# Position-row norms from one product of the squared table with shifted tokens, and the first two head groups side by side

### What is the reference?

```python
seq_mask = seq_inputs != 0
length = seq_mask.sum(1, keepdims=True)
coo = jnp.arange(T)[None, :] * seq_mask
pe = emb_table[(length - coo) * seq_mask]             # B x T x H, position rows
A_in = rel / norm                                     # same token, at or before, not 0
nrm = jnp.sqrt(jnp.sum(pe * pe, axis=1, keepdims=True))   # B x 1 x H, over the tokens
pe = pe / jnp.maximum(nrm, EPS)
h_n = jnp.einsum('bth,oh->bto', pe, W_in)
h = jnp.einsum('bji,bjh->bih', A_in, h_n) + b_oah
...
h = h + relu_attention(layernorm(h))
h = h + head_attention_and_ffn(layernorm(h))
```

### What was edited?

Token graph: the squares of the rows and their sums leave the rounds. In their place the norms of all batches come from one product ahead of the rounds. `placed` (batches by 256 table rows) holds each batch's nonzero tokens moved right by its offset; the move is made bit by bit, POOL splitting the offset into its eight bits and DVE doing one step of two operations for each bit. PE turns `placed`, DVE squares the table (`rows2`), and PE adds the product of the two to that of the zero tokens with the square of row 0. ACT makes the power -0.5 of all norms at once, by a logarithm and an exponential, ahead of its first scaling; POOL has no work in the rounds. Head attention: the second group's turn and keys use banks 6 and 7 and are issued right behind those of the first, and the halves of the queries alternate between the two pairs of banks.

```diff
--- before.py
+++ after.py
@@ -137,22 +137,23 @@
         id_t = sb("a_id_t", [T, B])
         off_t = sb("a_off_t", [T, B])
         key_t = sb("a_key_t", [T, B])
-        seen_t = sb("a_seen_t", [T, B])
+        placed = sb("a_placed", [B, 2, 2 * T])
+        bit = sb("a_bit", [B, 4, 8])
+        placed_t = sb("a_placed_t", [T, 2, B])
+        rows2 = sb("a_rows2", [T, 2, H])
         emb0 = sb("a_emb0", [1, H])
         sq0 = sb("a_sq0", [1, 2 * H])
-        base = sb("a_base", [128, B // 2])
+        inv = sb("a_inv", [128, B // 2])
         w_in = sb("a_w_in", [128, 128])
         b_oah = sb("a_b_oah", [128, H])
         pe_rows = sb("a_pe_rows", [T, 4, GB, H + 1])
         id_rows = sb("a_id_rows", [128, 4, GB, T], I32)
         rel = sb("a_rel", [T, 4, GB, T])
-        sq = sb("a_sq", [T, 4, GB, H])
         rn = sb("a_rn", [T, 2, GB, 2])
         agg = sb("a_agg", [T, 2, GB, H])
-        inv = sb("a_inv", [128, 4, 4])
         xt = sb("a_xt", [128, 2, 2, T])
-        S = signals(nc, ctx, "a", "ids consts weights zeroed ones idf seen count row row_i id_t off_t key_t seen_t "
-                    "sq0 base ps_count ps_id ps_base pe_in0 pe_in1 pe_in2 pe_in3 row_in0 row_in1 row_in2 row_in3 rel sq ps_agg ps_nrm rn rn1 agg inv0 inv1 inv "
+        S = signals(nc, ctx, "a", "ids consts weights zeroed ones idf seen count row row_i id_t off_t key_t "
+                    "sq0 table rows2 clear bit taken rest half placed ps_placed placed_t ps_sums sums logs ps_count ps_id pe_in0 pe_in1 pe_in2 pe_in3 row_in0 row_in1 row_in2 row_in3 rel ps_agg rn rn1 agg inv "
                     "ps_xt xt ps_h h stats")
         table = ins["table"]
 
@@ -167,7 +168,6 @@
                 return
 
             at_least(eng, S["ps_agg"], g - 3)
-            at_least(eng, S["sq"], g - 3)
             eng.dma_start(id_rows[:, s, :, :], ins["x"][bass.ds(g * GB, GB), :].rearrange("(o b) t -> o b t", o=1)
                           .to_broadcast([128, GB, T])).then_inc(S[f"row_in{s}"], 16)
             for q in range(GB):
@@ -180,6 +180,7 @@
                 sp.dma_start(ids[:], ins["x"]).then_inc(S["ids"], 16)
                 sp.dma_start(cst[:], ins["consts"]).then_inc(S["consts"], 16)
                 sp.dma_start(emb0[:], ins["table"][128:129, :]).then_inc(S["weights"], 16)
+                sp.dma_start(rows2[:], ins["table"].rearrange("(c j) h -> j c h", c=2)).then_inc(S["table"], 16)
                 sp.dma_start(b_oah[:], ins["b_oah"].to_broadcast([128, H])).then_inc(S["weights"], 16)
                 sp.wait_ge(S["zeroed"], 1)
                 sp.dma_start(w_in[0:H, 0:H], ins["W_in_t"]).then_inc(S["weights"], 16)
@@ -197,11 +198,18 @@
                 for u in range(4):
                     pool.memset(pe_rows[:, u, :, H:H + 1], 1.0).then_inc(S["ones"], 1)
 
-                def roots(it, g, u, s):
-                    pool.wait_ge(S["inv0"], g + 1)
-                    pool.tensor_tensor(inv[:, s, 2:4], inv[:, s, 0:2], cst[:, C_NHALF:C_NHALF + 1].to_broadcast([128, 2]), ALU.pow).then_inc(S["inv"], 1)
-
-                rounds_out(NG // 2, [(1, roots)])
+                pool.wait_ge(S["count"], 2)
+                for k in range(7, -1, -1):
+                    d = cnt[:, 1:2] if k == 7 else bit[:, 2, k + 1:k + 2]
+                    if k < 7:
+                        pool.wait_ge(S["rest"], 7 - k)
+                    for j, op in enumerate((ALU.is_ge, ALU.is_lt)):
+                        pool.tensor_scalar(bit[:, j, k:k + 1], d, float(1 << k), None, op).then_inc(S["bit"], 1)
+                    if k:
+                        pool.wait_ge(S["bit"], 2 * (8 - k))
+                        pool.tensor_scalar(bit[:, 3, k:k + 1], bit[:, 0, k:k + 1], -float(1 << k), None, ALU.mult).then_inc(S["taken"], 1)
+                        pool.wait_ge(S["taken"], 8 - k)
+                        pool.tensor_tensor(bit[:, 2, k:k + 1], bit[:, 3, k:k + 1], d, ALU.add).then_inc(S["rest"], 1)
 
             @block.vector
             def _(dve):
@@ -210,6 +218,8 @@
                 dve.wait_ge(S["idf"], 1)
 
                 dve.tensor_scalar(seen[:], idf[:], 0.0, None, ALU.not_equal).then_inc(S["seen"], 1)
+                dve.memset(placed[:, 0, T:2 * T], 0.0).then_inc(S["clear"], 1)
+                dve.tensor_scalar(placed[:, 0, 0:T], idf[:], 0.0, None, ALU.not_equal).then_inc(S["clear"], 1)
                 dve.wait_ge(S["seen"], 1)
                 dve.tensor_reduce(cnt[:, 0:1], seen[:], X, ALU.add).then_inc(S["count"], 1)
                 dve.wait_ge(S["count"], 1)
@@ -223,17 +233,30 @@
                 dve.wait_ge(S["id_t"], 1)
 
                 dve.tensor_scalar(off_t[:], id_t[:], 0.0, -0.5, ALU.is_equal, ALU.mult).then_inc(S["off_t"], 1)
-                dve.tensor_scalar(seen_t[:], id_t[:], 0.0, None, ALU.not_equal).then_inc(S["seen_t"], 1)
                 dve.wait_ge(S["off_t"], 1)
                 dve.tensor_tensor(key_t[:], id_t[:], off_t[:], ALU.add).then_inc(S["key_t"], 1)
                 dve.wait_ge(S["weights"], 64)
                 for k in range(2):
                     dve.tensor_tensor(sq0[0:1, k * H:(k + 1) * H], emb0[:], emb0[:], ALU.mult).then_inc(S["sq0"], 1)
-                dve.wait_ge(S["ps_base"], 1)
-                dve.tensor_copy(base[:], ps[2][:, 0:B // 2]).then_inc(S["base"], 1)
-                dve.wait_ge(S["base"], 1)
+                dve.wait_ge(S["table"], 16)
+                dve.tensor_tensor(rows2[:], rows2[:], rows2[:], ALU.mult).then_inc(S["rows2"], 1)
+
+
+                dve.wait_ge(S["clear"], 2)
+                for i in range(8):
+                    k = 7 - i
+                    x, y, n = placed[:, i % 2], placed[:, 1 - i % 2], 1 << k
+                    dve.wait_ge(S["bit"], 2 * (i + 1))
+                    if i:
+                        dve.wait_ge(S["placed"], i)
+                    dve.tensor_scalar(y, x, bit[:, 1, k:k + 1], None, ALU.mult).then_inc(S["half"], 1)
+                    dve.wait_ge(S["half"], i + 1)
+                    dve.scalar_tensor_tensor(y[:, n:2 * T], x[:, 0:2 * T - n], bit[:, 0, k:k + 1], y[:, n:2 * T], ALU.mult, ALU.add).then_inc(S["placed"], 1)
+                dve.wait_ge(S["ps_placed"], 1)
+                dve.tensor_copy(placed_t[:].rearrange("p c b -> p (c b)"), ps[2][:, 0:2 * B]).then_inc(S["placed_t"], 1)
+                dve.wait_ge(S["ps_sums"], 1)
+                dve.tensor_scalar(inv[:], ps[3][:, 0:B // 2], 1e-24, None, ALU.max).then_inc(S["sums"], 1)
                 dve.wait_ge(S["key_t"], 1)
-                dve.wait_ge(S["seen_t"], 1)
                 dve.wait_ge(S["consts"], 16)
                 W.vector_a(dve)
                 W.vector_b(dve)
@@ -247,13 +270,6 @@
                             rel[:, s, q, :], id_rows[:, s, q, :], key_t[:, bass.ds(g * GB + q, 1)],
                             cst[:, C_KEEP_JI:C_KEEP_JI + T], ALU.is_equal, ALU.mult)
                     ins_.then_inc(S["rel"], 1)
-                    dve.wait_ge(S[f"pe_in{s}"], 16 * GB * nth(it, s))
-                    at_least(dve, S["ps_nrm"], g - 3)
-                    for q in range(GB):
-                        ins_ = dve.scalar_tensor_tensor(
-                            sq[:, s, q, :], pe_rows[:, s, q, 0:H], seen_t[:, bass.ds(g * GB + q, 1)],
-                            pe_rows[:, s, q, 0:H], ALU.mult, ALU.mult)
-                    ins_.then_inc(S["sq"], 1)
 
                 def mean(it, g, u, s):
                     a = ps[u][:, 0:GB * 66].rearrange("p (b c) -> p b c", b=GB)
@@ -266,13 +282,6 @@
                     dve.tensor_tensor(agg[:, u, :, :], a[:, :, 0:H],
                                       rn[:, u, :, 1:2].to_broadcast([T, GB, H]), ALU.mult).then_inc(S["agg"], 1)
 
-                    dve.wait_ge(S["ps_nrm"], g + 1)
-                    at_least(dve, S["xt"], g - 3)
-                    for p in range(2):
-                        ins_ = dve.tensor_scalar(inv[:, s, p:p + 1], ps[2 + u][:, p:p + 1], base[:, bass.ds(2 * g + p, 1)], 1e-24,
-                                                 ALU.add, ALU.max)
-                    ins_.then_inc(S["inv0"], 1)
-
                 def store(it, g, u, s):
                     dve.wait_ge(S["ps_h"], g + 1)
                     dve.tensor_tensor(H_all[:, bass.ds(g * GB, GB), :],
@@ -295,13 +304,21 @@
                 act.wait_ge(S["row_i"], 1)
                 act.wait_ge(S["ones"], 4)
 
+                def inverse():
+                    act.wait_ge(S["sums"], 1)
+                    act.activation(inv[:], inv[:], ACT.Ln).then_inc(S["logs"], 1)
+                    act.wait_ge(S["logs"], 1)
+                    act.activation(inv[:], inv[:], ACT.Exp, scale=-0.5).then_inc(S["inv"], 1)
+
                 def turned(it, g, u, s):
+                    if isinstance(it, int) and g == 0:
+                        inverse()
                     act.wait_ge(S["ps_xt"], g + 1)
-                    act.wait_ge(S["inv"], g + 1)
+                    act.wait_ge(S["inv"], 1)
                     at_least(act, S["ps_h"], g - 1)
```

(77 more changed lines are left out.)

### What did one profiled run look like?

The page is one execution under the profiler, slowest core; times in us unless marked ns, Lnnn a source line. Parts: engine busy times, 40 slices in busy tenths (PEclk is TensorE's granted clock), DMA queues, the critical chain, the costliest instruction groups (busy, mean ns, idle before and its releaser), DMA issues.

```text
span 1065.8 us, 25338 instructions
## 1 busy us (share of the span) xinstructions
PE 980.7 (92%) x8958; PEld 641.9 (60%) x8958; DVE 840.3 (79%) x2654; ACT 519.9 (49%) x946; POOL 261.0 (24%) x340
## 2 busy tenths in 40 slices
PE   4898979995799999999999999999999999968885
PEld 4898869994355555555555555555555555425554
DVE  3899989996377888888888888888888887736875
ACT  0111134452255655655665555565555656536663
POOL 0121210002004223322422332232232233242443
PEclk9956669996599999999999999999999999979998
DMA  3333300000000000000000000000000000000112
GB/s 105 111 97 102 106 4 2 1 2 10 11 19 17 14 14 22 13 14 22 14 13 14 22 14 13 23 13 13 16 20 13 14 22 14 3 1 21 40 49 52
DMA packets 52583, 29.02 MB, mean 27 GB/s; under 512 B 41682, under 2 KB 44130, under 8 KB 52466
## 3 DMA queue, kind: packets, MB, share of 16 engines
q1 hardware_dynamic: 39922, 20.76, 7.8%
q10 hardware_dynamic: 12544, 6.71, 2.3%
HBM read 13.80 MB, written 4.19 MB: 17 GB/s over the span
## 4 chain that ended last, share of the span: by engine, by line
PE 67%; DVE 3%; issue 2%; POOL 2%; ACT 1%; SPq 0%; DMA 0%; POOLq 0%; ACTq 0%
PE bank L1022 13%; PE bank L1034 12%; PE bank L1041 10%; PE bank L1010 9%; PE bank L996 7%; PE bank L1026 3%; PE bank L1011 3%; PE bank L978 2%; POOL c_qk L1206 2%; PE bank L986 2%; PE bank L1340 2%; PE bank L1354 1%; PE bank L1333 1%; DVE c_qk L1226 1%; PE bank L971 1%
## 5 line engine op out<-in xcount | busy, mean ns | idle before, releaser
L920 ACT ACTIVATE c_p<-bank 128x1024 f32<-128x1024 f32 x256 | 248.2, 1021 | 251.8 <-PE bank L1026 251.8
L774 DVE TENSOR_REDUCE c_nmax<-bank 128x4 f32<-128x512 f32 (+3 forms) x512 | 226.5, 485 | 61.5 <-PE bank L1011 59.5
L714 POOL TENSOR_TENSOR c_oz<-c_oz,c_gs 128x256 f32<-128x256 f32 x128 | 78.2, 642 | 496.7 <-DVE c_gs L816 496.7
L1022 PE MATMUL bank<-c_qk 32*128 32x512 f32 x1024 | 146.9, 643 | 0.4 <-DMA c_qk<-c_nmax_t 0.4
L1010 PE MATMUL bank<-c_kbd,c_qk 128*128 128x512 bf16 (+3 forms) x512 | 140.5, 315 | 1.2 <-DVE c_nmax L774 0.6
L1034 PE MATMUL bank<-c_p,c_v 128*32 128x512 f32 x1024 | 136.4, 604 | 4.0 <-ACT c_p L920 3.9
L1041 PE MATMUL bank<-w_sel,c_om 128*128 128x84 f32 x1024 | 137.4, 277 | 0.8 <-DVE c_om L783 0.8
L1041 PEld LDWEIGHTS bank<-w_sel,c_om 128*128 128x128 f32 x1024 | 124.1, 191 | 18.1 <-DVE c_om L783 1.7
L1022 PEld LDWEIGHTS bank<-c_qk 32*128 32x128 f32 x1024 | 40.2, 183 | 107.2 <-ACT c_qk L906 50.3
L783 DVE TENSOR_TENSOR c_om<-bank,c_live 128x512 f32<-128x512 f32 x128 | 88.2, 689 | 18.5 <-PE bank L1034 12.1
L906 ACT ACTIVATE c_qk<-bank,w_b_q 128x512 f32<-128x512 f32 x128 | 80.9, 683 | 36.2 <-PE bank L996 36.2
(11 more groups left out here) (176 smaller groups left out, 1574.2 us busy)
## 6 DMA issues: line engine op xcount, KB each, us to landing
c_kbd<-c_qk SPq DMA_DIRECT2D x128, 64.0 KB, 2.0
a_id_rows<-in_x SPq DMA_DIRECT2D x16, 256.0 KB, 3.3
a_id_rows<-in_x ACTq DMA_DIRECT2D x16, 256.0 KB, 3.4
c_qk<-c_nmax_t SPq DMA_DIRECT2D x256, 4.0 KB
out_h<-c_qk SPq DMA_DIRECT2D x16, 256.0 KB, 2.6
a_pe_rows<-in_table SPq DMA_DIRECT2D x64, 32.0 KB, 2.4
a_pe_rows<-in_table ACTq DMA_DIRECT2D x64, 32.0 KB, 2.2
cst<-in_consts SPq DMA_DIRECT2D x1, 642.0 KB, 4.3
```

Of the source, the lines that this page charges most:

```text
L774: i = dve.tensor_reduce(nmax[:, u, b // 2, :, b % 2, a], MB[(3 * b + j) % 2][:, at:at + NH * w] .rearrange("p (n w) -> p n w", n=NH), X, A ...
L920: act.activation(P[:, b % 2, 2 * h:2 * h + 2, :].rearrange("p n c -> p (n c)"), banks[:, 2 * h * 512:(2 * h + 2) * 512], ACT.Exp).then_inc ...
L1022: pe.matmul(ps[n], K[r, q, b, :], Q[r, q, b, :], start=True, stop=False, skip_group_check=True)
```

### How fast was the old version?

| | before |
|---|---|
| median of 3 runs | 1068.56 us (1066.96 to 1070.91) |
| profiled execution, its own time | 1067.72 us |
| span of its profile | 1065.8 us, 25338 instructions |
| busy PE / DVE / ACT / POOL | 980.7 / 840.3 / 519.9 / 261.0 us |

### What was predicted before the run?

DVE and PE were taken to hold the token graph's rounds together, with ACT as the next limit. 1068.6 - 17 (rounds) + 4 (front) - 5 (head attention) = 1050.6 us, forecast as 1050, range 1040 to 1060 at 8 in 10.

### Faster or slower?

New time over old: 0.9768, so faster.

The changed kernel takes 1045.2 us (median of 4, 1044.38 to 1045.49) where the kernel before took 1069.74 us in the same series (median of 4, 1066.96 to 1073.26): the ratio is 0.9768, with a 95% interval of 0.9736 to 0.9799. The forecast of 1050 us, range 1040 to 1060, holds the time.

What follows compares the result with a forecast made beforehand.

Steps and rivals of the forecast that it cites:

- The rounds: Token graph: a pair of groups takes 6.3 us, 1.3 us less, over 13 or 14 rounds: -17 us.
- ACT as the next limit: Token graph: without squares and sums, ACT's starting transfers and scaling two groups limits a pair to 6.3 us.
- joint holders of the rounds: Token graph: DVE and PE together hold the steady rounds, 7.6 us per pair, neither idle before the removed rows.
- The front: Before the token graph: weight products wait for eight shift steps, 6 to 7 us, partly beside loads: +4 us.
- The start of the head attention: Head attention's first 20 us: side by side, most of PE's 5.15 us of waits goes: -5 us.
- The other side: Transfers and semaphore loops hold rounds at 7.6 us, POOL-DVE bit chain costs 12 us: about 1076 us; slower 0.04.

### Why the prediction came near, and which terms were mis-sized

The main cause of the measured outcome is that the token graph's rounds became shorter: a pair of groups takes 6.24 us instead of 7.75 us, and with the filling and draining of the pipeline that stage fell from 126.1 to 102.5 us. Most of it is work that left DVE: with the squares alone put back on DVE a pair took 7.28 us (1063.2 us for the kernel), with the sums alone put back on PE 6.68 us (1056.1 us). The prediction's direction and range were right, 1050 us against 1045.2 us, but all three of its terms were too small, by 6.6, 6.1 and 4.4 us. That the sum came near was luck: the second is a cost, and its error took back half of the other two.

1. **The rounds: -17 us forecast, -23.6 us measured.** The step "7.6 us per pair become 6.3, with ACT as the next limit" was nearly exact in its number: 7.75 became 6.24, 19.6 us over the 13 rounds from ACT's first scaling to its fourteenth. What was left out was the end: from the fourteenth scaling to the end of the stage it took 14.8 us before and 11.1 us after, and DVE's busy time in it fell from 13.85 to 10.38 us. That is another 3.7 us. The forecast took DVE and PE as joint holders of the rounds. Per pair the runs give 1.04 us for DVE's squares and 0.44 us for PE's sums, together 1.48 of the 1.51 us. These are not shares that add up over the stage: with the squares alone back it took 121.0 us, with the sums alone 114.2 us, 18.5 and 11.7 us more than the 102.5 us of the changed kernel, together more than the 23.6 us saved; either of them alone made the end 16 us long. The additions of the base on DVE and the powers on POOL, which the change also took out of the rounds, were put back by no run, so that their part stays open.

2. **Why DVE weighs more.** In 80 us of the kernel before, 21 groups cost DVE 18.2 us for squares and PE 17.7 us for sums, about 1.7 us per pair each. But PE's next operation waits for the mean that DVE makes behind the squares. The forecast read that neither engine had idle time before the rows that the change takes out; that left out 1.8 us of DVE's waits for rows before its squares, and PE's waits for the mean, 7.9 us of those 80 us:

```profile
PE bank L351 <- DVE a_agg L266: 7.9, 7, 2.5
```

   (Waits of the kernel before: total us, times, longest.) With the squares back, PE waited 11.5 us of 80 for the mean, and in the changed kernel not at all. The granted clock of the 80 us was 0.68 before, 0.73 after and 0.57 with the squares back; whether the lower clock cost time there is not shown.

3. **The new limit.** In the changed kernel ACT starts one group's transfers and scales two groups in every round, and its timeline fills the round: 1.14 us of scaling, 0.34 us for starting the ids, 0.8 us for loading an offset, 3.7 to 3.9 us for the rows, and scaling again 0.35 us later. PE's speed does not set the round: from the fourth round on, in four kernels with this token graph, a round took 6.04 to 6.43 us, at granted clocks between 0.50 and 0.97. In the changed kernel one round at 0.97 took 6.29 us, with PE busy for 3.48 us, and one at 0.50 took 6.06 us. PE waits 12.9 us of 80 for ACT now. That ACT holds the rounds is argued from this, and not shown by a change of ACT's work. The one run that meant to lighten ACT, by letting SP start all ids, took 1058.6 us, with DVE waiting 20.1 us of 80 for ids; it neither confirms nor refutes this.

4. **The front: +4 us forecast, +10.1 us measured. This is the step that failed.** The forecast priced the eight shift steps by DVE's two operations, 6 to 7 us in all, and let part of that hide behind the loads of weights. But a step also needs four operations on POOL, in a chain that decides the next bit; they take longer than DVE's two (1.33 against 0.86 us in the lines below). Timeline of the changed kernel, one step of the chain:

```profile
13.69 0.51 POOL L207 TENSOR_SCALAR a_bit<-a_bit 128x1 f32<-128x1 f32 x2
14.24 0.38 DVE L252 TENSOR_SCALAR a_placed<-a_placed,a_bit 128x256 f32<-128x256 f32 x1 [0.68 <-POOL a_bit L207]
14.29 0.37 POOL L210 TENSOR_SCALAR a_bit<-a_bit 128x1 f32<-128x1 f32 x1
14.65 0.48 DVE L254 SCALAR_TENSOR_TENSOR a_placed<-a_placed,a_bit 128x252 f32<-128x252 f32 x1
14.73 0.45 POOL L212 TENSOR_TENSOR a_bit<-a_bit 128x1 f32<-128x1 f32 x1
15.27 0.39 POOL L207 TENSOR_SCALAR a_bit<-a_bit 128x1 f32<-128x1 f32 x2
15.69 0.35 DVE L252 TENSOR_SCALAR a_placed<-a_placed,a_bit 128x256 f32<-128x256 f32 x1 [0.56 <-POOL a_bit L207]
```

   From one step to the next it is 1.45 us for DVE here (14.24 to 15.69), and before the two shifts shown DVE waited 0.68 and 0.56 us for POOL; over six steps POOL took 1.57 us a step (7.27 to 16.70). The shifts run from 8.1 to 18.0 us; transposes, copy and the new product take it to 21.36 us, where the weight products start, 10.1 us later than before (11.30 us). They don't need the shifted tokens, they only stand behind them in PE's order, as their copies and the first graph stand behind the shifts in DVE's. An estimate divides the miss of 6.1 us: with the forecast's own 6.7 us for the shifts they would end at 14.8 us, and with the 3.4 us behind them the weight products would start at 18.2 us, 6.9 us late. So about 3 us of the miss are POOL's part of the chain, and the other 3 us are work that the forecast took to be hidden, or too small, and that was not. With four of the eight steps taken out the first graph started 6.3 us earlier and the kernel took 1037.6 us.

5. **The start of the head attention: -5 us forecast, -9.4 us measured.** The forecast counted PE's waits. Windows from the first turn to the first product for a maximum, before and then after (length, busy of PE, PEld, DVE, ACT, POOL, clock, DMA):

```profile
257.60:277.07 19.47, 14.31 (x68) 9.73 (x68) 3.39 (x16) 5.93 (x10) 0.17 (x1) 0.50 0.11 28
```

```profile
244.35:254.59 10.24, 10.11 (x68) 8.40 (x68) 3.38 (x16) 5.60 (x10) 0.17 (x1) 0.69 0.19 46
```

   The waits did go, from 5.16 us (19.47 - 14.31) to 0.13 us (10.24 - 10.11), as forecast. But the same 68 PE instructions also took 10.11 us instead of 14.31 us. The granted clock, 0.50 (1.2 GHz) throughout before, rose inside the stretch to 1.00 (2.4 GHz) once PE had worked without a gap, so the mean is 0.69. That is the 4.2 us that the forecast lacked: at full speed the work would take about 7.2 us by the one (14.31 x 0.50) and 7.0 us by the other (10.11 x 0.69), an estimate, so nearly all of the difference is the clock. The Trainium skill's page "TensorE: Matmul & The Clock Gate" (section "Part 1: The HAM clock gate") says that the clock is gated by how busy PE has been recently, with these two levels; the trace agrees. With the serial order kept and PE given filler products in its waits, the clock rose as well, and one step from query to query behind the rise took 2.50 instead of 3.44 us. Ahead of the rise the fillers made the chain longer; the stage gained 1.2 us, and the kernel's time did not change (1052.2 us against 1052.4 us).

6. **The other side.** That the rounds would stay at 7.6 us, with 12 us lost at the front, came nearly true in its second half (10.1 us) and not in its first, and a slower kernel would have needed both.

### What carries over to other kernels?

Price a chain that crosses two engines by its slower link and by the hand-overs: here POOL's four operations on one column, not DVE's two on 256, set the 1.6 us of a step. What stands behind such a chain in an engine's order pays for it, needed or not. Where PE loses waits in a stretch at the lower clock, count what the clock gives back too, here 4.2 us beside 5.0 us of waits. And where two engines have nearly as much work in a round, look for the one whose result the other waits for: its work weighed more here.

### What did the runs show of the hardware?

Some of POOL's operations on one column became slower as the chain went on: of the seven that take off a bit (`L210`) the quickest took 218 ns, at the start of the chain, the median 380 ns and the slowest 695 ns, and the first step of the chain took 1.06 us (6.21 to 7.27 us) where the next six took 1.57 us each. The compares of the later steps (`L207`), most of which run while DVE waits for them, stayed at a median of 217 ns. The Trainium skill's page "GPSIMD Engine Reference" (section "8. Key points") says that this engine shares its SBUF interfaces with VectorE and contends with operations of two SBUF inputs. The trace agrees with it, as the slowest one (695 ns, from 7.79 us) ran beside such operations of DVE; but no run here took them away, so that the cause is not shown.

Starting a transfer isn't free for the engine that starts it: four row transfers with their offsets keep ACT for 3.7 to 3.9 us per round, over three times its 1.14 us of scaling.
